# Edge layers of a graph network: broadcast rows loaded per group into eight slots, source numbers asked for by ACT

**Profiler page.** How to read it: one execution, slowest core, us unless ns; L and a number is a source line. 1 busy time by engine, 2 the same in 40 slices (tenths; PEclk the granted TensorE clock), 3 DMA queues, 4 the chain that set the end, 5 groups by cost and what they waited for, 6 DMA issues and landing times.

```text
span 11364.3 us, 186567 instructions
## 1 busy us (share of the span) xinstructions
PE 6470.3 (57%) x41826; PEld 4560.8 (40%) x41827; DVE 4668.9 (41%) x11834; ACT 2669.7 (23%) x4811; POOL 8373.5 (74%) x7503
## 2 busy tenths in 40 slices
PE   4777777766777777657677777423333333333266
PEld 3554455544444444444444444312222222222165
DVE  4444444433333333233333333365555555555455
ACT  2222222222222222222222222221111111111166
POOL 4777777757777777757777777678888888888843
PEclk9888888877888888878888888755555555555588
DMA  4666666665666666656666666645555555555487
GB/s 118 180 181 182 180 181 180 182 124 146 182 181 180 182 180 182 172 104 182 181 181 181 180 183 182 129 75 70 71 71 71 71 71 71 71 71 71 70 286 264
DMA packets 1068602, 1653.17 MB, mean 145 GB/s; under 512 B 305240, under 2 KB 615525, under 8 KB 1052656
## 3 DMA queue, kind: packets, MB, share of 16 engines
q1 hardware_dynamic: 614236, 1014.59, 27.3%
q0 software_dynamic: 433200, 483.93, 25.8%
q10 hardware_dynamic: 21120, 154.11, 7.2%
HBM read 1005.24 MB, written 649.20 MB: 146 GB/s over the span
## 4 chain that ended last, share of the span: by engine, by line
DMA 22%; POOL 17%; issue 12%; PE 3%; DVE 2%; ACT 1%; SPq 0%; POOLq 0%; DVEq 0%; ACTq 0%
DMA rel_tab<-work 17%; POOL agg L703 10%; POOL rel_tab L730 6%; DMA agg<-tab_b,agg 3%; DMA tab_a<-rel_tab 2%; POOL work L677 1%; DMA agg<-col_src 1%; POOL tab_a L745 1%; PE ps L816 1%; DVE tab_a L1529 1%; PE ps L823 1%; PE ps L929 0%; PE ps L814 0%; ACT work L1114 0%; PE ps L922 0%
## 5 line engine op out<-in xcount | busy, mean ns | idle before, releaser
L703 POOL DMA_INDIRECT agg<-tab_b,agg x5280 | 4997.8, 947 | 1714.9 <-issue 1560.1
L730 POOL DMA_INDIRECT rel_tab<-work x1760 | 2740.7, 1557 | 585.0 <-issue 421.0
L1351 DVE TENSOR_TENSOR_SCAN agg<-agg,ps 128x512 f32<-128x512 bf16 x1320 | 1686.3, 1278 | 3081.6 <-PE ps L823 3081.6
L814 PE MATMUL ps<-ident,agg 128*128 128x128 f32 x5280 | 1717.9, 325 | 1943.7 <-DMA agg<-tab_b,agg 1913.2
L816 PE MATMUL ps<-agg,tab_a 128*128 128x128 bf16 x15840 | 2195.5, 252 | 0.0
L823 PE MATMUL ps<-agg,w 128*128 128x512 f32 x2640 | 1916.7, 816 | 7.5 <-ACT agg L1029 4.2
L816 PEld LDWEIGHTS ps<-agg,tab_a 128*128 x15840 | 1640.8, 111 | 266.4 <-issue 0.5
L814 PEld LDWEIGHTS ps<-ident,agg 128*128 128x128 f32 x5280 | 865.0, 164 | 2138.9 <-issue 1756.2
L1029 ACT ACTIVATE agg<-ps 128x512 f32<-128x512 f32 x1320 | 788.1, 597 | 3465.3 <-PE ps L816 3435.2
L886 PE MATMUL ps<-work 128*128 128x128 bf16 x1760 | 267.2, 307 | 2326.5 <-DVE work L1486 2326.2
L1034 ACT ACTIVATE agg<-ps 128x512 f32<-128x512 f32 x1320 | 788.2, 597 | 1733.9 <-PE ps L837 1618.2
(11 more groups left out here) (161 smaller groups left out, 4927.7 us busy)
## 6 DMA issues: line engine op xcount, KB each, us to landing
scan_rows<-agg SPq DMA_DIRECT2D x1320, 256.0 KB
agg<-row_dst SPq DMA_DIRECT2D x330, 512.0 KB
agg<-row_cut SPq DMA_DIRECT2D x330, 512.0 KB
rel_tab<-zeros ACTq DMA_DIRECT2D x330, 456.0 KB
tab_a<-rel_tab SPq DMA_DIRECT2D x291, 512.0 KB, 5.2
work<-row_key SPq DMA_DIRECT2D x440, 256.0 KB, 3.3
agg<-tab_b,agg POOLq DMA_INDIRECT x5280
rel_tab<-work POOLq DMA_INDIRECT x1760
```

Source lines behind the costliest of these rows:

```text
L703: g.indirect_dma_start(rows[k][:, t, :], None, tab_b, bass.IndirectOffsetOnAxis(ap=idx[at.h][:, at.j * GT + t:at.j * GT + t + 1], axis=0)) ...
L730: g.indirect_dma_start(rel_tab[tab], bass.IndirectOffsetOnAxis(ap=r_row[k][:, t:t + 1], axis=0), msg[k][:, t, :], None, compute_op=ALU.add ...
L814: mm(to, rows[at.k][:, t, :], ident[:, :], is_transpose=True, start=True, stop=False)
L1351: v.tensor_tensor_scan(scan[at.s], cut, ps[:, 2 + at.s, :], scan[1 - at.s][:, GT * P - 1:GT * P], ALU.min, ALU.max).then_inc(s_scan, 1)
```

**Old kernel.**

| what | value |
|---|---|
| measured | 11374.31 us, median of 3 runs (11368.31 to 11376.7) |
| profiled execution | 11366.22 us, its span 11364.3 us |
| GpSimd busy | 8373.5 us (74%) |
| TensorE busy | 6470.3 us (57%) |
| VectorE busy | 4668.9 us (41%) |
| ACT busy | 2669.7 us (23%) |
| gathers of `tab_b` (L703) | 5280, 947 ns each, 4997.8 us busy, 1714.9 us idle before them |
| of that idle, ended by issue / source numbers / TensorE | 1560.1 / 134.5 / 20.2 us |
| transfers, mean over the span | 145 GB/s |

**Computes.**

```python
def _edge_conv(x, src, dst, W1, b1, W2, b2, n_nodes):
    xi = x[dst]
    xj = x[src]
    m = jnp.concatenate([xi, xj - xi], axis=-1)
    h = jax.nn.relu(m @ W1 + b1) @ W2 + b2
    agg = jax.ops.segment_max(h, dst, num_segments=n_nodes)
    return jnp.where(jnp.isfinite(agg), agg, 0.0)
...
x = _layernorm(x + three_edge_convs(x), axis=-1)
# relational layer: per type and source node the mean of x[dst], times weights[type], summed over types, relu
x = _layernorm(x + relational(x, weights, src, edge_type_8, dst), axis=-1)
```

**Patch.** The four half-sized broadcast buffers become eight slots, one for each group of a pass, with the destination row and the cut row side by side. SP loads a slot for the next pass right behind that group's store, so there are sixteen loads of a fourth of the size in a pass instead of four. ACT, not SP, asks for the source numbers (and in layer 0 for the end columns), right behind the relu of a half's last group. The last pass of layers 0 and 1 loads for the first pass of the next layer. Nothing of the computation changes.

```diff
--- before.py
+++ after.py
@@ -212,8 +212,7 @@
         a = Area(agg, NBT * P)
         idx = [a.cut(HT, I32) for _ in range(2)]
         end_c = [a.cut(HT) for _ in range(2)]
-        dst_bc = [a.cut(HT * P, BF16) for _ in range(2)]
-        cut_bc = [a.cut(HT * P, BF16) for _ in range(2)]
+        two = [a.cut(GT * 2 * P, BF16).rearrange("p (c e) -> p c e", c=2) for _ in range(LG)]
         rows = [a.cut(GT * P).rearrange("p (t f) -> p t f", f=P) for _ in range(LG)]
         hot_t = [a.cut(GT * P, BF16) for _ in range(2)]
         h1 = [a.cut(GT * P) for _ in range(2)]
@@ -293,7 +292,7 @@
         s_tv = sem("s_tv")
         s_idx = [sem(f"s_idx{k}") for k in range(2)]
         s_endc = [sem(f"s_endc{k}") for k in range(2)]
-        s_bc = [sem(f"s_bc{k}") for k in range(2)]
+        s_two = [sem(f"s_two{k}") for k in range(LG)]
         s_rows = [sem(f"s_rows{k}") for k in range(LG)]
         s_st = [sem(f"s_st{k}") for k in range(2)]
         s_sent = sem("s_sent")
@@ -515,46 +514,28 @@
                     sp.wait_ge(s_neg, 1)
                 sp.dma_start(scan_rows[SENT:SENT + 1, :], b2neg[:, l * P:(l + 1) * P]).then_inc(s_sent, 16)
 
-                def load_idx(i, h):
-                    sp.dma_start(idx[h], col_src[:, bass.ds((i * 2 + h) * HT, HT)]).then_inc(s_idx[h], 16)
-                    if l == 0:
-                        sp.dma_start(end_c[h], col_end[:, bass.ds((i * 2 + h) * HT, HT)]).then_inc(s_endc[h], 16)
-
-                def load_bc(i, h):
-                    sp.dma_start(dst_bc[h], row_dst[bass.ds((i * 2 + h) * HT, HT), :].rearrange("t e -> (t e)")
-                                 .partition_broadcast(P)).then_inc(s_bc[h], 16)
-                    sp.dma_start(cut_bc[h], row_cut[bass.ds((i * 2 + h) * HT, HT), :].rearrange("t e -> (t e)")
-                                 .partition_broadcast(P)).then_inc(s_bc[h], 16)
-
-                def store_group(i, k):
+                def load_two(i, k):
                     at = Lt(l, i, k)
-                    sp.wait_ge(s_h2e, at.G + 3)
-                    tick()
-                    sp.dma_start(scan_rows[bass.ds(at.g * GT * P, GT * P), :].rearrange("(p t) f -> p t f", t=GT),
-                                 h2e[at.s].rearrange("p (t f) -> p t f", f=P)).then_inc(s_st[at.s], 16)
-
-                def store_body(i, last=False):
-                    for h in range(2):
-                        end = Lt(l, i, h * HG + HG - 1)
-                        store_group(i, h * HG)
-                        store_group(i, h * HG + 1)
-                        if not last:
-                            sp.wait_ge(s_p1, end.G + 1 + SLOTS)
-                            tick()
-                            load_idx(i + 1, h)
-                        store_group(i, h * HG + 2)
-                        if not last:
-                            sp.wait_ge(s_scan, end.G + 3)
-                            tick()
-                            load_bc(i + 1, h)
-                        store_group(i, h * HG + 3)
-
-                for h in range(2):
-                    load_idx(0, h)
-                    load_bc(0, h)
+                    for c, of in enumerate((row_dst, row_cut)):
+                        sp.dma_start(two[k][:, c, :], of[bass.ds(at.g * GT, GT), :].rearrange("t e -> (t e)")
+                                     .partition_broadcast(P)).then_inc(s_two[k], 16)
+
+                def store_body(i, following):
+                    for k in range(LG):
+                        at = Lt(l, i, k)
+                        sp.wait_ge(s_h2e, at.G + 3)
+                        tick()
+                        sp.dma_start(scan_rows[bass.ds(at.g * GT * P, GT * P), :].rearrange("(p t) f -> p t f", t=GT),
+                                     h2e[at.s].rearrange("p (t f) -> p t f", f=P)).then_inc(s_st[at.s], 16)
+                        if following is not None:
+                            load_two(following, k)
+
+                if l == 0:
+                    for k in range(LG):
+                        load_two(0, k)
                 with loop(sp, 0, NL - 1) as i:
-                    store_body(i)
-                store_body(NL - 1, last=True)
+                    store_body(i, i + 1)
+                store_body(NL - 1, 0 if l < 2 else None)
 
             def root_x(i, s, whole=True):
                 c = 2 * i + s
@@ -1020,13 +1001,23 @@
                     b_chunk(l, NC // 2 - 1, 1)
                 mid_part(l, NC // 2 - 1, 1)
 
-            def step(l, i, k, lo=False, hi=False):
+            def load_idx(l, i, h, ends=False):
+                act.dma_start(idx[h], col_src[:, bass.ds((i * 2 + h) * HT, HT)]).then_inc(s_idx[h], 16)
+                if ends:
+                    act.dma_start(end_c[h], col_end[:, bass.ds((i * 2 + h) * HT, HT)]).then_inc(s_endc[h], 16)
+
+            def step(l, i, k, lo=False, hi=False, following=None, wrap=False):
                 live = lambda d: not ((lo and k < d) or (hi and k >= d))
                 if live(0):
                     at = Lt(l, i, k)
                     act.wait_ge(s_p1, at.G + 1 + SLOTS)
                     act.wait_ge(s_p2, at.G + 1)
                     a_(h1[at.s], ps[:, at.s, :], ACT.Relu).then_inc(s_h1, 1)
+                    if at.j == HG - 1 and following is not None:
+                        if l == 0:
+                            act.wait_ge(s_ends, at.G + 3)
+                            tick()
+                        load_idx(l, following, at.h, ends=l == 0 and not wrap)
                 if live(2):
                     at = Lt(l, i, k, 2)
                     act.wait_ge(s_p3, at.G + 3)
@@ -1050,15 +1041,24 @@
                 act.wait_ge(s_lo, NC * (l + 1) + 2)
                 for s in range(2):
                     act.wait_ge(s_bd[s], 8 * NC * (l + 1))
+                if l == 0:
+                    for s in range(2):
+                        act.wait_ge(s_store[s], 96 * (NQ // 2))
+                    for h in range(2):
+                        load_idx(0, 0, h, ends=True)
                 for k in range(LG):
-                    step(l, 0, k, lo=True)
+                    step(l, 0, k, lo=True, following=1)
                     if k % HG == HG - 1:
                         clear(l, 0, k // HG)
-                with loop(act, 1, NL) as i:
+                with loop(act, 1, NL - 1) as i:
                     for k in range(LG):
-                        step(l, i, k)
+                        step(l, i, k, following=i + 1)
                         if k % HG == HG - 1:
                             clear(l, i, k // HG)
+                for k in range(LG):
+                    step(l, NL - 1, k, following=0 if l < 2 else None, wrap=True)
+                    if k % HG == HG - 1:
+                        clear(l, NL - 1, k // HG)
                 for k in range(2):
                     step(l, NL, k, hi=True)
                 if l == 0:
@@ -1328,11 +1328,9 @@
                 live = lambda d: not ((lo and k < d) or (hi and k >= d))
                 if live(0):
                     at = Lt(l, i, k)
-                    if at.j == 0:
-                        dve.wait_ge(s_bc[at.h], 32 * (at.n + 1))
+                    dve.wait_ge(s_two[at.k], 32 * (at.n + 1))
                     dve.wait_ge(s_p1, at.G - 1 + SLOTS)
-                    v.tensor_scalar(hot_t[at.s], dst_bc[at.h][:, at.j * GT * P:(at.j + 1) * GT * P], pidx[:, 0:1], None,
-                                    ALU.is_equal).then_inc(s_hot, 1)
+                    v.tensor_scalar(hot_t[at.s], two[at.k][:, 0, :], pidx[:, 0:1], None, ALU.is_equal).then_inc(s_hot, 1)
                     if l == 0:
                         if at.j == 0:
                             dve.wait_ge(s_endc[at.h], 16 * (at.n + 1))
@@ -1347,8 +1345,7 @@
                     dve.wait_ge(s_p2, at.G + 3)
                     dve.wait_ge(s_p3, at.G + 1)
                     dve.wait_ge(s_scan, at.G + 2)
-                    cut = cut_bc[at.h][:, at.j * GT * P:(at.j + 1) * GT * P]
-                    v.tensor_tensor_scan(scan[at.s], cut, ps[:, 2 + at.s, :],
+                    v.tensor_tensor_scan(scan[at.s], two[at.k][:, 1, :], ps[:, 2 + at.s, :],
                                          scan[1 - at.s][:, GT * P - 1:GT * P], ALU.min, ALU.max).then_inc(s_scan, 1)
                     if l == 0 and at.j == HG - 1:
                         dve.wait_ge(s_found, at.G + 3)
```

**Outcome.** Run time stayed within half a per cent, up by 0.26%.

| | before | after |
|---|---|---|
| time, 14 runs each | 11370.97 us (11366.17 to 11377.9) | 11390.57 us (11376.39 to 11453.0) |
| profiled execution, its span | 11366.22, 11364.3 us | 11492.85, 11491.0 us |
| start to the first addition into the relational tables | 7492.9 us | 7517.1 us |
| last stage: GpSimd's first sum of tables to the end | 575.0 us | 677.6 us |

The change is slower: 19.6 us by the medians. The ratios in this document compare the means, which the longest runs raise: here 1.0026, 95% interval 1.0014 to 1.0038, or 29.4 us. It also spreads: 77 us between its runs, where before it was 12. The profiled execution is longer than any of the timed ones, so the profile shows an extreme case and has to be read with that in mind. Of the 126.7 us between the two profiled executions 24.1 us lie in front of the last stage and 102.6 us in it.

A forecast was written before the change was run, and what follows sets the result against it. GpSimd's gathers were taken to set the pace in the edge layers, with gains only at layers' ends and starts. 15 - 4 + 4 = 15 us less, 11374 to 11359 us, range 11325 to 11384 us.

The forecast's parts named there:

- The steady part has nothing to give: Edge layers' middle: waits for source numbers are ordinary gaps of at most 0.3 us, 9.2 us in 2100; nothing to gain.
- the smaller pieces cost nothing there: Edge layers' steady part: 1 KB broadcast pieces cost nothing, since TensorE and the transfers have slack.
- An earlier request saves 5 us in each of three tails, 15 us: Layers' ends: ACT asks for source numbers about 12 us sooner, saving 5 us a tail, 15 us for three.
- the prediction's 8.8: Middle layer's tail: source numbers are asked for 8.8 us after GpSimd ran dry, which stands still for 25.46 us.
- The bubble of 7 us: Middle layer's tail: ACT idles 10.90 us where the next time it is 3.90, so 7 us reach the consumer.
- The next layer's rows cost 2 us in each of two tails: Tails of layers 0 and 1: moving the next layer's 2 MB of broadcast rows costs 2 us each, 4 together.
- Crossing the layer's end gives 2 us, twice: Layers' starts: loading the next layer's first pass across the end gives about 2 us, twice.
- the long wait in front: Layers' starts: the 16.99 us wait is mostly for the node table's last store, landing just before the source numbers.
- Sum of the touched part: Edge layers' tails and starts together: 15 - 4 + 4 = 15 us less.
- no change within 0.2%: Whole kernel: time stays within 0.2% of before; chance 0.59.
- The rival that the tails are bound by the transfer engines: Layers' tails: smaller pieces and 2 MB more add 10 to 15 us each, ending near 11400 us; no separate chance.
- The other rival, that the whole stand comes back: Layers' tails: the whole stand of 16 to 25 us each comes back, giving about 11310 us; no separate chance.

**Why the prediction was wrong.**

The prediction was 15 us faster; the kernel became 19.6 us slower. The main cause of the measured loss lies outside the code that the change touches, in the last stage, where SP loads the relational tables block by block, GpSimd adds two of them and VectorE the third. The change makes SP's program 50 instructions longer in front of that stage. With that, SP's request for the fourth block's tables becomes instruction 492, and SP issues it 3.5 to 3.8 us after its buffer is free, beside an instruction load; before it was 0.09 us. The transfers run empty and the loop begins out of step. In part of the executions GpSimd's sums (2.35 us) then fall onto VectorE's small operations and each holds the other up, for a few blocks or for the whole stage: 677.6 us instead of 575.0 in one execution, 581.2 in another of the same kernel.

Two runs show it. With 34 idle instructions put into SP's setup, and all else as changed, the request came after 0.09 us again, and the kernel was 6.5 us slower than before instead of 19.6 and 24.0 (ratio 1.0005, interval 0.9996 to 1.0014, instead of 1.0026 and 1.0033). With the last stage's sum of tables moved from GpSimd to VectorE in both kernels, they were 3.7 us apart, with the request still 3.40 us late in the changed one. So the last stage holds 13 to 16 of the 19.6 us. The late request makes the slow rhythm likelier and does not decide it: in two profiles of variants of the changed kernel it was 3.35 and 3.48 us late, and the last stage took 571.5 and 571.8 us.

By the Trainium skill ("Runtime: NRT & Kernel Launch", Instruction fetch mechanics) an engine's instructions are refilled in blocks of 256, mostly out of sight, and a jump out of the two blocks at hand has to wait for a load. The traces agree in so far as the late request goes with an added instruction packet (two in each profile with a late request, none or one in each of the others) and with the place in the program. The late request stands in straight code, so that the rule on jumps does not cover it; which block ends where the traces do not show, and that SP waits for its own code is inferred from these two facts.

Point by point:

- The steady part has nothing to give and the smaller pieces cost nothing there: right. The waits for source numbers in 2100 us stayed gaps of 0.3 us (9.2 us before, 7.3 after), and the slots alone gave gathers of 944 ns as before.
- An earlier request saves 5 us in each of three tails, 15 us: wrong, and this term had the sign of the forecast. GpSimd's stands were 25.0, 25.5 and 16.1 us before and 25.7, 26.8 and 26.2 after, though in the middle layer ACT asked 1.0 us after GpSimd ran dry and SP 7.9 (the prediction's 8.8 counts from the start of the last gather, and ACT's request came 7 us sooner in the drain, not 12). With ACT's requests alone the time was 11369.8 against 11371.6 us. What was missed is why the tails are slow: the empty tiles there gather the same row 128 times. In the tail the transfer engines are 0.95 busy at 61 GB/s, and the gather that needs the 8 KB of source numbers starts 25.7 us after they are asked for, with the drain of the gathers. With other rows in the padding the changed kernel took 11271 us, 1.1% less, and the stands were gone. The bubble of 7 us was real, but it was not the request's.
- The next layer's rows cost 2 us in each of two tails: undersized in the middle layer. From its last gather to the next one of results it took 34.8 us, against 27.0 before and 27.4 when nothing crosses. At the first layer's end the profiles of the kernel before, with edits elsewhere, differ among themselves by more than 10 us, so that no size can be read there.
- Crossing the layer's end gives 2 us, twice: 1.2 us where it can be read. From the store of the bias row to the first gather of the last layer it is 1.6 us instead of 2.8; the long wait in front was indeed one for the node table (15.98 us with nothing of the source numbers in it, 16.99 before). Drain and start together, from the middle layer's last gather to the last layer's first, crossing lost: 188.7 us, against 179.3 before and 182.5 when nothing crosses.
- Sum of the touched part: forecast 15 us faster; measured 4 to 7 us slower by the medians (3.7 us with that sum on VectorE, 6.5 with the code shifted). Pairs of single profiles put it higher: the last stage starts 24.1 us later in the first pair, 12.7 in the pair with the sum on VectorE and 6.8 in another pair. In the first pair some 14 us of it are slower gathers (5011.6 us busy against 4997.8), and the kernel before has them too in one of its other profiles (5011.0). By the medians the touched part alone would have been "no change within 0.2%", which the prediction held likeliest.
- The rival that the tails are bound by the transfer engines, and that it ends near 11400 us: the direction and the time came close, but not by that mechanism, which is luck. The tails are bound so, but smaller pieces and crossing rows were to cost 10 to 15 us each, and the whole touched part gave 4 to 7 us. The other rival, that the whole stand comes back, fell.
- What failed are two steps. The 15 us of the tails were taken for the request's, and nothing of them came. And every stage behind the edge layers was taken as unchanged, because its code is: this term, put at nothing, measured 13 to 16 us and carried the time out of the range, which went to 11384 us, to 11390.6. Nothing in the prediction asks how close that stage runs to a worse rhythm.

Still open: why the slots alone, whose request is on time, spread from 11365 to 11408 us, so that a cause of smaller slips remains; how late the first load has to be, since one that came 1.1 us late was mostly absorbed (11385.1 against 11380.9 us); what sends one execution with a late request into the slow rhythm and lets another go; and what the 34 added instructions moved elsewhere in SP's program, which no run separates from the one request.

**What to carry to other kernels.**

Where a change moves a stage that it does not touch, compare the start of that stage in both traces instruction by instruction: a request that is issued microseconds after its release, with nothing before it on its queue, may be waiting for its own code; idle instructions put in front of it test that. A loop in which two engines share a resource can have two rhythms; look at the spread of the runs and at a second profile before reading the first as the cause. And before asking for something earlier, ask why it lands late.

**What the runs showed of the hardware.**

- Gathers of one row by all 128 partitions are much slower than gathers of different rows. While GpSimd issued them at the same rate, the core moved 114 GB/s with the transfer engines 0.98 busy, against 166 GB/s at 0.67; with only the outstanding ones left it was 62 GB/s at 0.94. Other rows in the padding made the changed kernel about 120 us faster (11390.6 to 11271.1 us, measured apart; 100 us below the kernel before beside it). The kernel before has the same tails and nearly the same stands, but was not run with other rows.
- While such gathers are outstanding, an 8 KB load on another queue took up to 25.7 us from its request to the gather that waits for it, on ACT's queue, and 17.6 us on SP's, where it was asked for 7 us further into the drain.
- A request in SP's program came 3.35 to 3.77 us late as instruction 492 and 0.09 us after its release as instruction 442 or 526. Of two executions with this late start one lost 6 us in the last stage, the other 103 us.
- VectorE's operation on 128x8 numbers took 0.17 us alone and 2.08 us beside GpSimd's sum of two SBUF tables. In the slow rhythm TensorE's granted clock was 0.74 to 0.76 of 2.4 GHz on average over 100 us, in the fast one 0.81 to 0.88; it did 341 to 368 products in 100 us there, against 408 to 432.
